# A graph layer on one core: the last eight row tiles in a rolled loop, and tile 61 gathered in two lots

**Profile.** The page is one execution under the profiler, slowest core; times in us unless marked ns, Lnnn a source line. Parts: engine busy times, 40 slices in busy tenths (PEclk is TensorE's granted clock), DMA queues, the critical chain, the costliest instruction groups (busy, mean ns, idle before and its releaser), DMA issues.

```text
span 663.0 us, 11700 instructions
## 1 busy us (share of the span) xinstructions
PE 556.3 (84%) x5184; PEld 420.7 (63%) x5184; DVE 602.7 (91%) x411; ACT 75.8 (11%) x205; POOL 285.5 (43%) x356
## 2 busy tenths in 40 slices
PE   4698787898788998787988887997888988799887
PEld 4587565576565665564666554765655755579887
DVE  2899999998999999999999999999999999999995
ACT  3400000001010100101001010010101001010111
POOL 7704444325433244534335434254432345427751
PEclk9898798998889989799988899898889889799999
DMA  9999999999999999999999999999999999999993
GB/s 353 423 421 422 420 422 419 422 420 421 422 421 423 423 422 422 423 421 423 422 422 423 421 423 422 421 424 421 422 423 421 424 421 423 422 422 419 418 401 121
DMA packets 41292, 273.07 MB, mean 412 GB/s; under 512 B 5424, under 2 KB 7344, under 8 KB 9392
## 3 DMA queue, kind: packets, MB, share of 16 engines
q0 software_dynamic: 38144, 268.45, 97.4%
q1 hardware_dynamic: 2880, 4.20, 1.8%
q10 hardware_dynamic: 240, 0.03, 0.0%
HBM read 270.57 MB, written 2.10 MB: 411 GB/s over the span
## 4 chain that ended last, share of the span: by engine, by line
DMA 41%; PE 40%; POOL 10%; DVE 5%; issue 4%; POOLq 0%; ACT 0%
DMA ring<-in_adj_dram,quarter 41%; PE acc L322 34%; POOL ring L479 9%; DVE ring L440 5%; PE acc L327 3%; PE acc L335 1%; PE rows_ps L342 1%; POOL quarter L473 0%; POOL rstd L506 0%; PE late_ps L348 0%; PE h_ps L348 0%; POOLq L59 0%; ACT sum_t L275 0%; DVE late_normed L436 0%; POOL ident L494 0%
## 5 line engine op out<-in xcount | busy, mean ns | idle before, releaser
L440 DVE STREAM_TRANSPOSE ring<-ring 128x2048 f32<-128x2048 f32 (+2 forms) x266 | 588.5, 2223 | 53.0 <-DMA ring<-in_adj_dram,quarter 48.9
L322 PE MATMUL acc<-ring,h 128*64 128x256 f32 x3584 | 454.2, 404 | 88.3 <-DVE ring L440 88.3
L322 PEld LDWEIGHTS acc<-ring,h 128*64 128x64 f32 x3584 | 311.7, 146 | 203.1 <-DVE ring L440 95.5
L479 POOL DMA_INDIRECT ring<-in_adj_dram,quarter x248 | 234.5, 945 | 347.6 <-PE acc L322 280.5
L327 PE MATMUL acc<-ring,h 128*64 128x128 f32 x1024 | 60.2, 274 | 3.9 <-DVE ring L440 3.9
L327 PEld LDWEIGHTS acc<-ring,h 128*64 128x64 f32 x1024 | 57.4, 137 | 4.8 <-issue 4.3
L259 ACT ACTIVATE sum_t<-acc,bias_col 128x256 f32<-128x256 f32 x22 | 10.4, 473 | 245.4 <-PE acc L322 245.4
L229 ACT COPY rows_sb<-rows_ps 128x128 f32<-128x128 f32 x30 | 8.0, 265 | 216.9 <-PE rows_ps L342 216.9
L335 PEld LDWEIGHTS acc<-x_t,ident 128*64 128x64 f32 x256 | 26.9, 179 | 7.3 <-issue 7.1
L335 PE MATMUL acc<-x_t,ident 128*64 (+1 forms) x256 | 27.4, 265 | 0.0
L540 POOL DMA_INDIRECT ring<-in_adj_dram,piece x24 | 22.9, 953 | 7.2 <-issue 7.2
(11 more groups left out here) (36 smaller groups left out, 41.9 us busy)
## 6 DMA issues: line engine op xcount, KB each, us to landing
ring<-in_adj_dram,quarter POOLq DMA_INDIRECT x248, 17.5
ring<-in_x_dram SPq DMA_DIRECT2D x1, 2048.0 KB, 8.5
out_dram<-normed SPq DMA_DIRECT2D x15, 128.0 KB, 7.0
ring<-in_adj_dram,piece POOLq DMA_INDIRECT x24, 22.0
out_dram<-late_normed SPq DMA_DIRECT2D x4, 32.0 KB, 2.4
w<-in_L_gnn_W_dram ACTq DMA_DIRECT2D x2, 16.0 KB, 6.5
bias_col<-in_L_gnn_b_dram ACTq DMA_DIRECT2D x1, 0.2 KB, 7.4
```

The lines of the kernel that those rows point to most:

```text
L322: return nc.tensor.matmul(bank(2 * i)[e * F:(e + 1) * F, 0:2 * P], h[:, chunk, :], rows, start=(chunk < 2), stop=(chunk >= CHUNKS - 2))
L440: return nc.vector.transpose(at, at)
L479: pool.indirect_dma_start(ring[:, s, n % RING, :], None, adj_quarters, bass.IndirectOffsetOnAxis(ap=quarter[:, j:j + 1], axis=0),).then_in ...
```

**Starting point.**

| | value |
|---|---|
| median of three runs | 664.82 us |
| profiled execution: own time, span | 664.84 us, 663.0 us |
| PE (TensorE products) | 556.3 us busy, 84% |
| PEld (TensorE weight loads) | 420.7 us, 63% |
| DVE (VectorE) | 602.7 us, 91% |
| ACT (ScalarE) | 75.8 us, 11% |
| POOL (GpSimd) | 285.5 us, 43% |
| mean DMA rate | 412 GB/s |
| granted TensorE clock, mean | 0.929 of full |
| transpose of a part (128 x 2048), DVE | 2.31 us |
| rstd of a block, POOL | 1.04 us, with the sum before it and the gaps about 1.3 us |
| last transpose ends | 655.54 us |
| last product ends | 658.42 us |

**Task.**

```python
def reference(x, adj, L0_gnn_W, L0_gnn_b):
    h = x @ W
    out = adj @ h + b
    return _layernorm(x + out, axis=-1)      # (v - mean) / sqrt(var + 1e-5)
```

**Change tried.** TensorE's eight single tiles become a loop of two turns over four tiles, so each turn has the same instructions: the waits take values that are computed from the turn, the first turn (tiles 56 to 59) uses the waits of lots too, and the early turn of a tile into rows (`tile_to_rows`) is done in both turns. For that, tiles 60 to 63 lie in the places of tiles 56 to 59 instead of those five tiles ahead, and their gathers wait for tiles 56 to 59. Tile 61 is gathered, transposed and multiplied in two lots of 1024 columns. One semaphore counts all transposes. Some small work changes its place in the order of VectorE and GpSimd.

```diff
-    LOTS = {TILES - 2: (1024, 1024), TILES - 1: (512, 512, 512, 512)}
+    LOTS = {TILES - 3: (1024, 1024), TILES - 2: (1024, 1024), TILES - 1: (512, 512, 512, 512)}
     END = TILES - len(LOTS)
+    END_BLOCK = LAST * TPB
...
+        def place_of(n):
+
+            return n % RING if n < END_BLOCK else (n - TPB) % RING
...
@@ block.tensor
-            for n in range(PAIRED, TILES):
-                b, t = divmod(n, TPB)
-
-                pe.wait_ge(sum_left, PAIRED - 2 if n == PAIRED else n - 1)
-                if n < END:
-                    pe.wait_ge(part_turned, (n + 1) * SPT)
-                    for chunk in range(CHUNKS):
-                        last = multiply(n, chunk, ring[:, :, n % RING, chunk * SQ:(chunk + 1) * SQ])
-                        if chunk == 1:
-                            add_x(bank(n)[:, 0:P], n * VPT // SQ, n * VPT % SQ)
-                        elif chunk == CHUNKS // 4 and b == LAST and t > 0:
-                            tile_to_rows(t - 1)
-                        elif chunk == CHUNKS // 2 and (t < 2):
-                            j = PAIRS - 2 + t + (HALF if b == LAST else 0)
-                            pe.wait_ge(rows_left, j)
-                            to_rows(j)
-                else:
-                    for k, at, width, lot in lots(n):
-                        pe.wait_ge(lot_turned, lot_turns[n, k])
...
+            with nc.Fori(0, 2, 1, engines=[ENG.PE]) as late:
+
+
+                for t in range(TPB):
+                    first, last_n = PAIRED + t, END_BLOCK + t
+
+                    ahead = PAIRED - 2 if t == 0 else first - 1
+                    pe.wait_ge(sum_left, ahead + late * (last_n - 1 - ahead))
+                    for k, at, width, lot in lots(last_n):
+                        whole = (first + 1) * SPT
+                        pe.wait_ge(part_turned, whole + late * (lot_turns[last_n, k] - whole))
+                        for chunk in range(at // SQ, (at + width) // SQ):
+                            last = multiply(t, chunk, lot[:, :, (chunk * SQ - at):(chunk * SQ - at + SQ)])
+                            if chunk == 1:
+                                add_x(bank(last_n)[:, 0:P], first * VPT // SQ,
+                                      first * VPT % SQ + late * (TPB * VPT))
+                            elif chunk == 8 and t > 0:
+                                pe.wait_ge(sum_left, (LAST - 1) * TPB + t + late * TPB)
                                 tile_to_rows(t - 1)
-                last.then_inc(tile_done, 1)
+                            elif chunk == 24 and t < 2:
+                                half = PAIRS - 2 + t + late * HALF
+                                pe.wait_ge(rows_left, half)
+                                to_rows(half)
+                    last.then_inc(tile_done, 1)
+            pe.wait_ge(sum_left, TILES)
             tile_to_rows(TPB - 1)
...
@@ block.vector
-                elif t == 2 and b >= 2 or n == END - 1:
+                elif t == 2 and b >= 2:
                     row_shift(b - 2)
...
-                    if (n, k) == (END, 1):
+                    if (n, k) == (TILES - 2, 0):
+                        row_shift(LAST - 2)
+                    elif (n, k) == (TILES - 2, 1):
                         row_stats(LAST - 1)
                         tile_moments(0)
                         tile_moments(1)
-                    elif (n, k) == (END + 1, 0):
+                    elif (n, k) == (TILES - 1, 0):
                         row_shift(LAST - 1)
-                    elif (n, k) == (END + 1, 2):
+                    elif (n, k) == (TILES - 1, 2):
                         tile_moments(2)
...
@@ block.gpsimd
             for n in range(END):
                 if n >= RING:
 
-                    pool.wait_ge(tile_done, done_with(n - RING))
+                    pool.wait_ge(tile_done, done_with(n - (RING if n < END_BLOCK else TPB)))
...
             for n in LOTS:
-                pool.wait_ge(tile_done, done_with(n - RING))
+                pool.wait_ge(tile_done, done_with(n - TPB))
                 for k, at, width, place in lots(n):
...
-                    if (n, k) == (END + 1, 1):
+                    if (n, k) == (TILES - 1, 0):
                         block_rstd(LAST - 2)
             block_rstd(LAST - 1)
```

More of the change, by code:

```diff
@@ L114, in gnn_residual_layernorm @@
         part_turned = sem("part_turned")
-        lot_turned = sem("lot_turned")
         tile_done = sem("tile_done")
@@ L146, in gnn_residual_layernorm @@
         out_tile = out.rearrange("(b t p) k -> b t p k", b=BLOCKS, t=TPB)[LAST]
+        def place_of(n):
+            return n % RING if n < END_BLOCK else (n - TPB) % RING
         def lots(n):
             at = 0
-            for k, width in enumerate(LOTS[n]):
-                yield k, at, width, ring[:, :, n % RING, at:at + width]
+            for k, width in enumerate(LOTS.get(n, (QUAD,))):
+                yield k, at, width, ring[:, :, place_of(n), at:at + width]
                 at += width
@@ L157, in subs @@
             return 1 if (n, k) == (TILES - 1, len(LOTS[n]) - 1) else TURN // LOTS[n][k]
-        lot_turns = {}
+        lot_turns = {(END_BLOCK, 0): (END_BLOCK + 1) * SPT}
+        assert END == END_BLOCK + 1
         for n, widths in LOTS.items():
             for k, width in enumerate(widths):
-                lot_turns[n, k] = max(lot_turns.values(), default=0) + SPT // subs(n, k)
+                lot_turns[n, k] = max(lot_turns.values()) + SPT // subs(n, k)
         def wraps(i):
@@ L323, in multiply_pair, with multiply @@
                                         start=(chunk < 2), stop=(chunk >= CHUNKS - 2))
-            def multiply(n, chunk, rows):
+            def multiply(t, chunk, rows):
                 e = chunk % 2
-                return nc.tensor.matmul(bank(n)[e * F:(e + 1) * F, 0:P], h[:, chunk, :], rows,
+                return nc.tensor.matmul(acc[t % 2][e * F:(e + 1) * F, 0:P], h[:, chunk, :], rows,
                                         start=(chunk < 2), stop=(chunk >= CHUNKS - 2))
@@ L346, in tile_to_rows @@
             def tile_to_rows(t):
-                pe.wait_ge(sum_left, LAST * TPB + t + 1)
                 nc.tensor.matmul(late_ps[t][:, 0:F], sum_t[:, LAST % 2, t * P:(t + 1) * P],
@@ L428, in tile_moments @@
             def tile_moments(t):
-                dve.wait_ge(late_rows_ready, t + 1)
+                dve.wait_ge(late_rows_ready, TPB - 1 + t + 1)
                 nc.vector.bn_stats(late_stats[:, t, :], late_ps[t][:, 0:F]).then_inc(late_stats_ready, 1)
@@ L444, in _ @@
                 for s in range(SPT):
-                    dve.wait_ge(part_landed[n % RING][s], (n // RING + 1) * 16)
-                    turn(ring[:, s, n % RING, :].rearrange("p (c r) -> p c r", r=SQ)).then_inc(part_turned, 1)
+                    dve.wait_ge(part_landed[place_of(n)][s], (n // RING + 1) * 16)
+                    turn(ring[:, s, place_of(n), :].rearrange("p (c r) -> p c r", r=SQ)).then_inc(part_turned, 1)
                 if t == 0 and b >= 2:
                     row_stats(b - 2)
-                elif t == 2 and b >= 2 or n == END - 1:
+                elif t == 2 and b >= 2:
                     row_shift(b - 2)
@@ L455, in _ @@
                             dve.wait_ge(landed, 16)
-                        turn(lot[:, s:s + subs(n, k), :].rearrange("p s (c r) -> p s c r", r=SQ)).then_inc(lot_turned, 1)
-                    if (n, k) == (END, 1):
+                        turn(lot[:, s:s + subs(n, k), :].rearrange("p s (c r) -> p s c r", r=SQ)).then_inc(part_turned, 1)
+                    if (n, k) == (TILES - 2, 0):
+                        row_shift(LAST - 2)
+                    elif (n, k) == (TILES - 2, 1):
                         row_stats(LAST - 1)
@@ L479, in load_part @@
                 pool.indirect_dma_start(
-                    ring[:, s, n % RING, :], None, adj_quarters,
+                    ring[:, s, place_of(n), :], None, adj_quarters,
                     bass.IndirectOffsetOnAxis(ap=quarter[:, j:j + 1], axis=0),
-                ).then_inc(part_landed[n % RING][s], 16)
+                ).then_inc(part_landed[place_of(n)][s], 16)
             load_part(0, 0)
```

**Effect.** The kernel now needs 0.54% more time.

The changed kernel takes 668.81 us (median of 7, 665.86 to 669.20) against 664.82 us before: ratio 1.0054, 95% interval 1.0045 to 1.0063. It is 4.0 us slower, 0.5%, and the interval leaves 1 out. Six of the seven times lie between 668.59 and 669.20 us. The profile at hand is of the seventh, 665.86 us (span 664.1 us), so it shows only a part of the loss. The first experiment adds a profile of an execution at 669.2 us.

A forecast was written before the change was run, and what follows sets the result against it. DMA and VectorE bound until about 632 us, then TensorE sets the end. 664.8 us before, plus 3.1 for the late end behind GpSimd's rstd and 0.9 for slow products, gives 668.8 us, 8 in 10 between 667.0 and 670.6.

The forecast's parts named there:

- a late start of the last products: End of TensorE: waiting for tile 62's sum, it goes on at 655.2 and ends at 661.5 us, 3.1 us later.
- a slow clock: TensorE's products after its idle stretch in tile 63 run slower: up to 2 us more, of which 0.9 was taken.
- The gain that was forecast: Tile 61 on TensorE: two lots remove its 1.9 us wait; the end gains less, 657.3 instead of 658.4 us.
- The prediction's other way: GpSimd's rstd comes before VectorE and ScalarE need it, last lot binds: 663.8 us; faster was given 0.05.
- Waits on computed values cost TensorE some tenths: TensorE in the new loop: waits whose values are computed cost it some tenths, with no exact size.
- The sum for GpSimd: After tile 57: 32 gathers, 40.2 us, and one rstd, 1.3; free at 649.8, block 14's rstd ready at 651.1 us.
- the start of tile 61's gathers: GpSimd: they wait for tile 57, done at 607.6 us; with added work in the loop, 608.3 was taken.
- ScalarE was to normalise tile 60 (the late apply) and then block 14, and to take tile 62's sum at 654.4 us: Late apply moves from 646.74 to 652.5 us, then block 14's normalisation (1.44), then tile 62's sum at 654.4 to 654.7.
- up to 2 us: Upper size of the slow products after TensorE's idle stretch, from 29 products in 5.5 us, 190 ns each against 111.
- VectorE was to end the last lot's transposes at 659.3 us: VectorE waits for block 14's rstd, resumes at 651.3 with 7.9 us left, ends near 659.3; last lot's products near 661.1.

The follow-up runs named there:

- The first experiment: The changed kernel run again with no edit, to get another profile: 669.21 us (664.82 to 669.87, 10 runs), ratio 1.0048.

**Why the prediction was right, and where it was off.**

The prediction said 668.8 us, slower, because GpSimd's reciprocal root of block 14 would come late behind the added gathers. The measured median is 668.81 us. The direction, the mechanism and the range held. The agreement to the last digit is luck: the sum was 3.1 us for a late start of the last products and 0.9 us for a slow clock, and both terms were mis-sized, in opposite directions.

- The main cause. In the changed kernel TensorE stands still for 3.1 to 3.9 us in its last tile, since ScalarE's sum of the tile before it is held behind work that waits for GpSimd, and in the profile of a 669.2 us execution the granted clock falls to half (1.2 GHz) while it stands. There the last 110 product records begin 1.7 us later than before (653.80 for 652.08) and take 9.04 us for 6.33, 2.7 us more: 4.4 us in all. With the sum alone moved ahead on ScalarE, GpSimd as late as ever, the kernel took 665.6 us; with 20 unused products put into the wait, and the sum as late as ever, it took 666.3 us.
- The gain that was forecast is real. Tile 61 begins at 632.3 us and not at 634.1. The prediction's other way, 663.8 us if the last lot sets the end, was nearly reached when the two lots and the new order of the small work were put into the kernel before, with its places and the distance of its gathers: 664.1 us.
- "Waits on computed values cost TensorE some tenths" was wrong, and no run shows such a cost. From one lone record near the start of tile 62 to the same in tile 63 it is 7.7 us in both kernels (642.88 to 650.62 before, 640.76 to 648.49 after), and the loop with tile 61 whole took 665.0 us, ratio 1.0002.
- The sum for GpSimd (32 gathers and one rstd behind the end of tile 57, then the rstd of block 14) was right in kind, too long by 1.7 us: that rstd was ready at 649.4 us, not 651.1. The term that missed most is the start of tile 61's gathers, 606.9 us (607.3 in the 669.2 us execution) and not 608.3, as tile 57 ended earlier than before (its sum at 606.6 and 607.0 us for 607.6) where a later end had been allowed for. The 32 gathers and one rstd took 41.2 us; I had 41.5.
- The prediction named both the added gathers and their later start, and the runs show what each is worth. GpSimd was through with its gathers at 639.6 us in the kernel before, at 643.7 with the two lots alone, at 647.1 with tile 61 whole in the changed kernel, and at 648.1 in the changed kernel. So 7.5 of its 8.5 us of delay come already without the lots, with gathers that wait for the tile four ahead and not five; the lots at the old distance brought 4.1. Before the run with tile 61 whole I took the four saved gathers for 5 us; GpSimd waited 2.95 us for tile 58 instead and began the last rstd only 0.9 us earlier.
- ScalarE was to normalise tile 60 (the late apply) and then block 14, and to take tile 62's sum at 654.4 us. The order held. The sum stood at 652.39 us, 1.7 us earlier for GpSimd's part and 0.3 us because block 14's normalisation began 0.31 us after the late apply, not behind it in full. So TensorE went on at 652.8 to 653.2 and not at 655.2, and the start of the last records moved by 1.1 to 1.7 us where 3.1 had been forecast.
- The slow clock was taken at 0.9 us, a share of "up to 2 us", and no reason was given for that share. It measured 2.7 us in the 669.2 us execution, and 3.0 with the slower start. The "up to 2 us" came from a row of the kernel before, 29 records in 5.5 us at 190 ns for 111; by itself that is 2.3 us, and the granted clock there, behind a wait of 4.52 us, was 0.50 up to 579 us and 1.00 from 580, so the row mixes both rates. The Trainium skill, page "TensorE: Matmul & The Clock Gate", Part 1 on the HAM clock gate, calls the half rate the default state, which activity releases. The trace agrees: granted 0.50 while TensorE stands in its wait of 3.94 us and up to 659 us, and 1.00 again from 659.4 us with the products running. The same part of the Trainium skill calls the number of slow products at the start of a kernel run-variable. Whether that is what parts our executions, no run here shows: the two with a profile differ in the length of the wait as well.
- VectorE was to end the last lot's transposes at 659.3 us. They ended at 656.8 us in the changed kernel, and TensorE did not wait for them; it did once the sum came early, and then they cost 0.7 us over the kernel before.

Both halves of the change are harmless alone, as measured: with the loop, the places and tile 61 whole 665.0 us, with the lots in the kernel before 664.1 us. The lots bring TensorE early to a sum that the new distance of the gathers makes late. What made three of 17 executions short was not tested. The one with a profile (665.86 us) has a wait of 3.13 us and full clock, the long one 3.94 us and half clock; that the length of the wait decides fits this but isn't shown. The other two, near 664.8 us, probably had no late start either; they have no profile.

**What to carry to other kernels.**

An engine that issues gathers and also does small arithmetic delays that arithmetic by the queue ahead of it, here 41.2 us for 32 gathers and one rstd: before a change moves gathers later, follow what stands behind the last of them, through every in-order engine, to the engine that sets the end. Where an engine in order holds a short instruction that the bottleneck needs, put it ahead of what waits for something slow: that order on ScalarE was worth 3.6 us here. And cost a wait of TensorE near the end with what follows it: here a wait of 3.94 us moved the start of the last products by 1.7 us and made them 2.7 us slower, while one of 3.13 us in another execution moved it by 1.1 us and left the clock up. Unused products in the wait took back 2.9 us.

**What the runs showed of the hardware that was not expected.**

22 unused products to one column half, all with the same weights, took 4.97 us, 226 ns each, while the tile's own, which go to the two halves in turn and change the weights each time, are 55 in 6.33 us (110 records), 115 ns each, both at a granted clock of 1.00. Unused products with both of these changed ran at the pace of the tile's own: 39 records in 2.40 us. Which of the two, the half or the weights, makes the difference was not separated.

Execution times of one kernel fell into two groups, about 4 us apart by their medians, without any difference in the program: 664.8 to 665.9 us three times and 668.2 to 669.9 us fourteen times. The one profile of the first seven executions was of the short kind.
